# Where the second layer's betas, coefficient and final bias are loaded and made

## What was changed

Betas and bias get tiles that live outside the two blocks. SyncE loads them in the experts' block behind that block's first two loads; VectorE makes the coefficient there after its last expert. The second layer loses both loads, the two additions, and the waits for them; the three semaphores that go need no clearing any more.

```diff
 def experts(...):
+        second_small_in, betas_added = sem("second_small_in"), sem("betas_added")
...
         def _(sp):
             sp.dma_start(slots[:, 1:, :], ...).then_inc(slots_in, 16)
             sp.dma_start(wg[:, :, :]..., ...).then_inc(small_in, 16)
+            sp.dma_start(betas[:, :], io["betas"].unsqueeze(0).to_broadcast([P, 3])).then_inc(second_small_in, 16)
+            sp.dma_start(bias_w[:, :], io["ffb"].unsqueeze(0).to_broadcast([P, D])).then_inc(second_small_in, 16)
...
             expert_loop(dve, body)
             weigh(E - 1, 1)
+            dve.wait_ge(second_small_in, 32)
+            V.tensor_tensor(coef[:, :], betas[:, 0:1], betas[:, 1:2], ALU.add).then_inc(betas_added, 1)
+            dve.wait_ge(betas_added, 1)
+            V.tensor_tensor(coef[:, :], coef[:, :], betas[:, 2:3], ALU.subtract)
 def second_layer(...):
...
                 if n.real():
                     loads(n)
-                if not n.at_least(1):
-                    sp.dma_start(betas[:, :], io["betas"].unsqueeze(0).to_broadcast([P, 3])).then_inc(small_in, 16)
-                    sp.dma_start(bias_w[:, :], io["ffb"].unsqueeze(0).to_broadcast([P, D])).then_inc(small_in, 16)
...
         def _(act):
-            act.wait_ge(coef_set, 1)
-
...
         def _(dve):
...
-                if not n.at_least(1):
-                    dve.wait_ge(small_in, 32)
-                    V.tensor_tensor(coef[:, :], betas[:, 0:1], betas[:, 1:2], ALU.add).then_inc(pre_set, 1)
-                    dve.wait_ge(pre_set, 1)
-                    V.tensor_tensor(coef[:, :], coef[:, :], betas[:, 2:3], ALU.subtract).then_inc(coef_set, 1)
 def program(...):
+        small = (sb("second_betas", [P, 3]), sb("second_coef", [P, 1]), sb("second_bias_w", [P, D]))
```

More of the change, by code:

```diff
@@ L40 @@
 SECOND_SEMAPHORES = (
-    "small_in x_in0 x_in1 x_in2 x_in3 side_in0 side_in1 pre_set coef_set sided_a sided_b bn0 bn1 mv0 mv1 "
+    "x_in0 x_in1 x_in2 x_in3 side_in0 side_in1 sided_a sided_b bn0 bn1 mv0 mv1 "
     "var0 var1 half_set rstd0 rstd1 xr_in0 xr_in1 side_in2 side_in3 xt_made0 xt_made1 xt_out0 xt_out1 sim_made att_done max_done "
@@ L1176, in expert_loop, with experts @@
         body(E // 2 - 1, c)
-def experts(nc, io, x1_dram, xn1_dram, slots_dram, ident, expert_max, expert_inv, weights, slots, xg, outer):
+def experts(nc, io, x1_dram, xn1_dram, slots_dram, ident, expert_max, expert_inv, weights, slots, xg, small, outer):
     wraw, up_h, up_l, down_h, down_l = weights
+    betas, coef, bias_w = small
     with ExitStack() as ctx:
@@ L1468, in _, with second_layer @@
             weigh(E - 1, 1)
+            dve.wait_ge(second_small_in, 32)
+            V.tensor_tensor(coef[:, :], betas[:, 0:1], betas[:, 1:2], ALU.add).then_inc(betas_added, 1)
+            dve.wait_ge(betas_added, 1)
+            V.tensor_tensor(coef[:, :], coef[:, :], betas[:, 2:3], ALU.subtract)
         return second_sems
-def second_layer(nc, io, x2_dram, out_dram, ident, second, sems):
+def second_layer(nc, io, x2_dram, out_dram, ident, second, small, sems):
     _, keys_m, keys_bias, values, ffn_w = second
@@ L1490, in second_layer @@
         side = [sb(f"side{n}", [P, TT, J]) for n in range(4)]
-        betas = sb("betas", [P, 3])
         neghalf = sb("neghalf", [P, TT])
-        coef = sb("coef", [P, 1])
-        bias_w = sb("bias_w", [P, D])
+        _, coef, bias_w = small
         sided = [sb(f"sided{n}", [P, TT, J]) for n in range(2)]
@@ L1512, in second_layer @@
         sim_ps, pt_ps, pv_ps, ff_ps = ps("sim"), ps("pt"), ps("pv"), ps("ff")
-        small_in = sem("small_in")
         x_in = [sem(f"x_in{n}") for n in range(4)]
@@ L1517, in second_layer @@
         side_in = [sem(f"side_in{n}") for n in range(4)]
-        pre_set = sem("pre_set")
-        coef_set, sided_a, sided_b = sem("coef_set"), sem("sided_a"), sem("sided_b")
+        sided_a, sided_b = sem("sided_a"), sem("sided_b")
         bn_done = [sem("bn0"), sem("bn1")]
@@ L1904, in program @@
             route(nc, io, ident, scores, slots_dram, expert_max, expert_inv, second, weights, xn1_dram, slots, xg)
-            second_sems = experts(nc, io, x1_dram, xn1_dram, slots_dram, ident, expert_max, expert_inv, weights, slots, xg, ctx)
-        second_layer(nc, io, x1_dram, out_dram, ident, second, second_sems)
+            second_sems = experts(nc, io, x1_dram, xn1_dram, slots_dram, ident, expert_max, expert_inv, weights, slots, xg, small, ctx)
+        second_layer(nc, io, x1_dram, out_dram, ident, second, small, second_sems)
 def kernel(**inputs):
```

## The computation

```python
# layer 1: cross-attention and a gated mixture of 8 experts (x1), then layer 2:
K, V = ctx @ Wk.T + bk, ctx @ Wv.T + bv
att = einsum('bsd,btd->bst', layernorm(x) @ Wq.T + bq, K) * scale
att = att + beta_risk * side + beta_prio * side - beta_impl * side
x = x + softmax(att) @ V
x = x + tanh(layernorm(x) @ weight @ aux1 @ aux2 + bias)
```

## Where the time went without the edit

| what | value |
| --- | --- |
| median of three runs | 919.59 us (919.45 to 920.4) |
| profiled execution, its own time | 920.05 us |
| span in its trace | 918.2 us |
| busy in the span: TensorE, VectorE | 831.0 us (90%), 639.6 us (70%) |
| busy in the span: ScalarE, GpSimd | 433.0 us (47%), 420.5 us (46%) |
| first load of the second layer issued | 821.02 us |

### One profiled run, no edit

One profiled execution on the slowest core, in us unless ns is written; L12 is line 12 of the kernel. 1 busy time (PEld: TensorE's weight loads), 2 busy tenths in 40 slices (PEclk: granted clock), 3 DMA queues, 4 the chain that ended last, 5 costly groups with the idle time before them and its releaser, 6 DMA issues. The chain is left out here.

```text
span 918.2 us, 19072 instructions
## 1 busy us (share of the span) xinstructions
PE 831.0 (90%) x6491; PEld 721.2 (79%) x6491; DVE 639.6 (70%) x1643; ACT 433.0 (47%) x877; POOL 420.5 (46%) x453
## 2 busy tenths in 40 slices
PE   5899999999999999999999777994889999908996
PEld 5788898888889888888987655773779889907885
DVE  3667777767776776777676723778488788506996
ACT  3564464546445545545554413332155655405663
POOL 0365555455555545555554611004314666523665
PEclk9999999999999999999999976996599999957999
DMA  6101101101110110011011015110345455335652
GB/s 242 48 2 53 41 12 53 46 12 47 51 40 11 51 51 22 29 51 40 11 35 36 13 34 217 38 38 1 93 142 135 130 152 108 40 60 156 194 171 91
DMA packets 50709, 64.28 MB, mean 70 GB/s; under 512 B 9953, under 2 KB 47202, under 8 KB 48994
## 3 DMA queue, kind: packets, MB, share of 16 engines
q1 hardware_dynamic: 44514, 55.22, 18.4%
q0 software_dynamic: 6144, 8.39, 5.4%
HBM read 46.81 MB, written 16.79 MB: 69 GB/s over the span
## 5 line engine op out<-in xcount | busy, mean ns | idle before, releaser
L511 POOL TENSOR_TENSOR a_prob<-a_prob,a_negmax 128x480 f32<-128x480 f32 x128 | 123.5, 986 | 193.1 <-DVE a_negmax L630 193.1
L519 POOL TENSOR_TENSOR a_prob<-a_prob,a_rden 128x480 f32<-128x480 f32 x128 | 124.9, 997 | 2.0 <-DVE a_rden L640 2.0
L544 DVE TENSOR_TENSOR a_otl<-ap_pv,a_oth 128x512 fp32r<-128x512 f32 x64 | 44.2, 691 | 88.1 <-ACT a_oth L459 88.1
L466 ACT ACTIVATE a_prob<-a_prob 128x480 f32<-128x480 f32 x128 | 74.0, 602 | 55.6 <-POOL a_prob L511 55.6
L451 ACT COPY a_pt<-ap_t 120x512 f32<-120x512 f32 x128 | 69.3, 589 | 51.1 <-PE ap_t L370 51.1
L357 PEld LDWEIGHTS ap_sim<-a_kt,a_qt 64*128 64x128 f32 x1024 | 62.3, 188 | 24.5 <-issue 24.2
L621 DVE TENSOR_TENSOR a_prob<-ap_sim,a_bias 128x480 f32<-128x480 f32 x128 | 77.6, 647 | 3.3 <-PE ap_sim L357 3.3
L267 PE MATMUL ap_job<-a_xnh,a_wqhi 128*128 128x256 f32 x256 | 76.8, 300 | 2.6 <-DVE a_wqlo L544 1.9
L370 PE MATMUL ap_t<-ident,a_prob 128*120 128x128 f32 x512 | 71.8, 283 | 6.5 <-POOL a_prob L519 6.5
L630 DVE TENSOR_REDUCE a_negmax<-a_prob 128x4 f32<-128x480 f32 x128 | 76.9, 642 | 0.0
L357 PE MATMUL ap_sim<-a_kt,a_qt 64*128 64x120 f32 x1024 | 74.1, 284 | 0.0
(11 more groups left out here) (254 smaller groups left out, 2144.7 us busy)
## 6 DMA issues: line engine op xcount, KB each, us to landing
expert_raw<-in_we SPq DMA_DIRECT2D x8, 1536.0 KB, 7.2
a_xin<-in_x SPq DMA_DIRECT2D x16, 256.0 KB, 2.9
a_xres<-in_x SPq DMA_DIRECT2D x16, 256.0 KB, 2.7
x<-a_x SPq DMA_DIRECT2D x16, 256.0 KB, 3.2
xn<-a_xn SPq DMA_DIRECT2D x16, 256.0 KB, 2.2
l_x<-x SPq DMA_DIRECT2D x16, 256.0 KB, 3.0
l_xr<-x SPq DMA_DIRECT2D x16, 256.0 KB, 2.7
out<-l_res SPq DMA_DIRECT2D x16, 256.0 KB, 2.2
```

What stands on the lines that cost most here:

```text
L466: nc.scalar.activation(ap, ap, ACT.Exp, scale=DH ** -0.5).then_inc(exped, 1)
L511: nc.gpsimd.tensor_tensor(ap, ap, negmax[g % 2][:, odd, :].unsqueeze(2).to_broadcast([P, TT * 2, J]), ALU.add).then_inc(shifted, 1)
L519: nc.gpsimd.tensor_tensor(ap, ap, rden[g % 2][:, odd, :].unsqueeze(2).to_broadcast([P, TT * 2, J]), ALU.mult).then_inc(normed, 1)
```

## Forecast, written ahead of the run

It took the second layer's startup wait for betas and bias as the bound. Scaling about 4.0 us earlier (828.90 to 824.9), a little taken off for the next batches' loads, gave 3.9 us: 919.59 to 915.7 us, range 914.4 to 917.4.

## Measured

The edit hardly moved the run time (-0.3%).

The changed kernel took 917.01 us (median of 7 runs), against 919.96 us for the kernel before on the same chip (7 runs). The ratio is 0.997, with a 95% interval of 0.9958 to 0.9982: 1.7 to 3.9 us faster.

A forecast was written before the change was run, and what follows sets the result against it.

The forecast's parts named there:

- The wait for the bias holds the head, and the change takes it off: Second layer's start: without the bias wait, ScalarE's first scaling and the copy behind it start about 4.0 us earlier.
- The first side tile is the next gate, landing 3.4 us behind its issue: Front of second layer: first side tile, issued at 821.46 us, lands at about 824.9 us, just when the transposes end.
- The feared case: Second layer's start: first or second side tile takes 6.0 us; 1.4 us saved, time 918.2 us; within 0.2% given 0.11.
- The bias load takes 6.0 us: Second layer's start: bias load holds the chain from 822.48 us for 6.01 us, before the additions and scaling at 828.90 us.
- A shift of the first batch is kept to the end: Second layer behind its head: it repeats every 4.74 us on VectorE, so the first batch's shift should last to the end.
- The added work in the experts' block costs nothing: Experts' block: the two loads land long before VectorE's last work; nothing charged for them or the two additions.

## Looking back

### Why the prediction held in its total, and which steps missed

The main cause of the gain: in front of the second layer's first batch, VectorE waited for the load of the final bias before it made a coefficient that does not need the bias, and ScalarE, which works in order, held the first transposed tile back behind that coefficient. With the wait for the bias alone put off to its first use, and neither load moved, the layer's first scaling started 4.20 us behind its first load instead of 7.88 us, the layer took 92.59 us instead of 97.18 us (95.10 to 95.65 us in three further traces of that layer), and the kernel was 2.0 us faster (1.1 to 2.8). With both loads issued again at their old place in the changed kernel and nobody waiting, the layer took 92.94 us, against 92.80 us in the changed kernel, so the emptier queue is not the cause. With the additions back in the layer it took 92.91 us, so their place is not either.

- **The wait for the bias holds the head, and the change takes it off.** Right, as above. The copy of the first transposed tile went from 8.28 us behind the layer's first load (829.30 minus 821.02) to 3.85 us (826.75 minus 822.90), 4.43 us earlier; the forecast was 4.0 us.
- **The first side tile is the next gate, landing 3.4 us behind its issue.** Missed, in the gate and the size. It was there after 2.60 us, and the chain went through the first x load (2.65 us) and the transposes instead; the copy waited 0.31 us for TensorE. In the traced pair that made the gain larger than forecast. The feared case, a first side tile as slow as the bias load, did not come.
- **The bias load takes 6.0 us.** The mechanism was right, but this term of the sum was one sample. Three more traces of the same unchanged layer (with the tiles, the loads, or the whole part of the change added to the experts' block only) show the bias landed 4.3 to 4.4 us behind its issue, the scaling 6.21 to 6.28 us behind the first load, and a layer of 95.10 to 95.65 us. Against 92.80 to 92.94 us without the wait, that is a gain of 2.2 to 2.9 us; with the 6.0 us of the first trace it is 4.2 to 4.4 us. Where the load stood at the same place and nothing at the head waited for it, it took 3.9 and 4.1 us, so the 6.0 us is the longest of six landings there.
- **A shift of the first batch is kept to the end.** Right: the copy came 4.43 us earlier and the layer was 4.38 us shorter. In five of the eight traces the first four mixing matmuls (softmax times values) took 1.91 us, and there the layer ended 88.9 to 89.1 us behind the start of that copy, with the bias wait or without; in the other three the granted clock rose within the head (0.52 to 0.55 in its mean, against 0.50 or 0.51), these matmuls took 1.03 to 1.63 us, and the layer ended 88.0 to 88.7 us behind that start.
- **The added work in the experts' block costs nothing.** True of the loads and the additions, and yet the block became longer by 0.93 us (165.57 to 166.50 us). The forecast had no term for the tiles that move. With nothing but the three tiles allocated outside the blocks, the block's last stretch went from 103.46 to 104.07 us; with the loads there and no other tile moved it took 103.53 us. The new addresses make 288 matmuls of that stretch take 3 ns more in the mean, 0.9 us in all, of which 0.6 us show in its length; 96 more in front of it slow down alike. Where traces with the same granted clock early in the block are compared, the whole block is 0.9 to 1.1 us longer with the tiles moved.

The total of 915.7 us, with a range of 914.4 to 917.4 us, took 3.9 us off and the measurement 2.95 us (1.7 to 3.9). In the traced pair, 4.38 us of gain less 0.93 us of price make 3.45 us; with the bias landed in 4.4 us, 2.2 to 2.9 us less 0.93 us make 1.3 to 2.0 us. The measured gain lies between the two. So the total was in part luck: with the bias landed in 4.4 us, the same sum gives 917.6 to 918.3 us, above the range. Two kernels that also move the tiles and lack the wait, timed in later runs, were 1.5 and 1.8 us faster than the kernel before, in keeping with the shorter landing. How often the bias takes 4.4 and how often 6.0 us stays open: only four traces hold that layer, and the times alone scatter by more (916.07 to 920.9 us in 35 runs of the kernel before on one chip).

The Trainium skill's page "DMA: Bandwidth & Descriptors", section "Rules for kernel authors", advises to issue a DMA early, compute meanwhile, and wait on its semaphore late. The traces agree: in the experts' block the bias load took 5.5 us to land and nobody waited, and a later wait with no earlier issue brought nearly the same layer (92.59 against 92.80 us).

### What to carry to other kernels

When one wait counts several loads, look which of them the next instruction needs: giving the slow one a semaphore of its own won the whole head (92.59 us against 95.10 to 97.18 us) without moving a load or a tile. A landing time read once is one sample (6.0 us, then 4.3 to 4.4 us three times), so a wait on it should be priced as a range. A tile whose life is made longer moves the addresses of others: compare the mean times of unchanged matmuls before and after.

### What the runs showed of the hardware

The time of a matmul depended on where its tiles lie. The tiles of the change shift later ones by 1,040 bytes per partition if packed (three, one and 256 numbers of 4 bytes), and the 128x256 matmuls of the experts' last product went from 276 to 279 ns in the mean, in five of five kernels with that shift and in none of three without; the granted clock of that stretch was 0.93 or 0.94 in all eight. Which of the operands matters wasn't tried.

TensorE's clock makes equal heads unequal. TensorE had been idle for some 20 us before the layer. The granted clock from the layer's first load to the first residual sum was 0.50 in the changed kernel (0.5 is the lower level, 1.2 of 2.4 GHz) and 0.55 with the bias wait put off alone, where the clock rose in time for the first four mixing matmuls. The timeline of the changed kernel:

```profile
834.12 1.91 PE L1627 MATMUL lp_pv<-second_values,l_pt 120*128 120x256 f32 x4
```

And with the bias wait put off alone:

```profile
830.89 1.03 PE L1625 MATMUL lp_pv<-second_values,l_pt 120*128 120x256 f32 x4
```

These 0.88 us made good a scaling that started 1.16 us later than in the changed kernel (4.20 against 3.04 us), and with it a copy that started 0.75 us later (4.60 against 3.85 us). The same holds in the experts' block: with the bias wait put off alone, TensorE got 0.88 of full clock in the block's second 14 us, where the kernel before got 1.00. The busy time and granted clock of that stretch (us, busy of PE, PEld, DVE, ACT, POOL, PEclk, DMA share, GB/s), bias wait put off:

```profile
666.39:680.39 14.00, 11.25 (x47) 8.93 (x46) 9.52 (x22) 6.66 (x11) 4.19 (x4) 0.88 0.41 142
```

The kernel before:

```profile
669.45:683.45 14.00, 11.23 (x53) 9.07 (x52) 11.07 (x24) 6.86 (x12) 3.69 (x4) 1.00 0.39 135
```

From GpSimd's first mark write on, that block took 103.47 us (819.01 minus 715.54), as in the kernel before (103.46 us), so its extra microsecond stands in front of that write, where the clock was lower, and not in any added work.

In that second 14 us the granted clock was 1.00 in five traces and 0.88 in three. Among the five, the whole block took 165.57 us in the kernel before and 166.47 to 166.57 us in the four with the tiles moved. Among the three it took 166.62 and 166.76 us without the shift and 167.69 us with the tiles alone. At either clock the shift costs 0.9 to 1.1 us, as much as the 0.93 us of the first pair.
